# First attention: score products on 32-row groups, the value sums of four heads gathered in one bank

**Trace summary.** How to read it: one execution, slowest core, us unless ns; L and a number is a source line. 1 busy time by engine, 2 the same in 40 slices (tenths; PEclk the granted TensorE clock), 3 DMA queues, 4 the chain that set the end, 5 groups by cost and what they waited for, 6 DMA issues and landing times. The chain is left out here.

```text
span 3698.6 us, 74718 instructions
## 1 busy us (share of the span) xinstructions
PE 3026.3 (82%) x22307; PEld 2223.6 (60%) x22339; DVE 2118.0 (57%) x5013; ACT 1587.1 (43%) x3405; POOL 623.8 (17%) x609
## 2 busy tenths in 40 slices
PE   2999999999688477379986756968639999999999
PEld 0333333433476433156754545857529999999999
DVE  7888888887364378742155450164555555555554
ACT  1787877878422233132323323513333333333332
POOL 4011110100001166521031041075220000000000
PEclk9999999999899799669997577988869999999999
DMA  5123233131501100031113013431130000000000
GB/s 184 34 92 98 90 94 95 55 93 42 171 20 30 32 24 20 4 133 48 57 50 123 0 66 113 140 91 56 46 103 1 6 6 6 0 6 6 6 6 6
DMA packets 219439, 208.09 MB, mean 56 GB/s; under 512 B 43843, under 2 KB 199136, under 8 KB 219126
## 3 DMA queue, kind: packets, MB, share of 16 engines
q1 hardware_dynamic: 210038, 180.62, 15.9%
q0 software_dynamic: 9216, 25.12, 2.0%
HBM read 130.17 MB, written 79.04 MB: 57 GB/s over the span
## 5 line engine op out<-in xcount | busy, mean ns | idle before, releaser
L675 DVE TENSOR_REDUCE l0a_mx<-l0a_ps_a 128x4 f32<-128x1024 f32 x512 | 610.6, 1219 | 137.3 <-PE l0a_ps_a L537 118.5
L629 ACT ACTIVATE l0a_pr<-l0a_ps_e 128x512 f32<-128x512 f32 x1024 | 601.1, 597 | 132.4 <-PE l0a_ps_e L547 110.1
L547 PE MATMUL l0a_ps_e<-l0a_q,l0a_k 128*128 128x256 bf16 x2048 | 401.3, 280 | 33.1 <-issue 22.7
L3328 DVE SCALAR_TENSOR_TENSOR l3f_sg<-l3f_sg,l3f_wt,l3f_ps_u 128x96 f32<-128x96 f32 x1024 | 252.9, 308 | 303.9 <-ACT l3f_sg L920 303.9
L547 PEld LDWEIGHTS l0a_ps_e<-l0a_q,l0a_k 128*128 128x128 bf16 x2048 | 161.6, 99 | 357.6 <-ACT l0a_pr L629 202.7
L920 ACT ACTIVATE l3f_sg<-l3f_ps_g 128x384 f32<-128x384 f32 x256 | 125.9, 492 | 568.5 <-PE l3f_ps_u L833 568.1
L537 PE MATMUL l0a_ps_a<-l0a_k,l0a_q 128*128 128x512 bf16 x1024 | 323.8, 400 | 10.0 <-DVE l0a_mx L675 8.5
L561 PE MATMUL l0a_ps_o<-l0a_pr,l0a_v 128*5 128x256 f32 x4096 | 316.0, 382 | 2.4 <-ACT l0a_raw L635 0.7
L833 PE MATMUL l3f_ps_g<-l3e_gate,l3f_xt 128*128 128x384 f32 x1536 | 315.9, 340 | 0.0
L833 PE MATMUL l3f_ps_u<-l3e_up,l3f_xt 128*128 128x384 f32 x1536 | 309.4, 335 | 0.0
L833 PE MATMUL l3f_ps_y<-l3e_down,l3f_ht 128*128 128x256 f32 x1536 | 306.0, 295 | 1.2 <-DVEq L985 1.2
(11 more groups left out here) (535 smaller groups left out, 5279.9 us busy)
## 6 DMA issues: line engine op xcount, KB each, us to landing
l0a_q<-l0a_qs SPq DMA_DIRECT2D x128, 96.0 KB
l0a_k<-l0a_ks SPq DMA_DIRECT2D x128, 96.0 KB
slots_in<-zero SPq DMA_DIRECT2D x1, 10240.0 KB, 33.0
l2e_xi<-slots_in SPq DMA_DIRECT2D x80, 128.0 KB, 2.0
slots_out<-l2e_yo SPq DMA_DIRECT2D x80, 128.0 KB, 1.7
l3w_raw<-l_grouped SPq DMA_DIRECT2D x16, 384.0 KB, 3.8
wbuf<-in_L_ffn_W_dram SPq DMA_DIRECT2D x4, 1408.0 KB, 12.4
l0a_ks<-l0a_kp SPq DMA_DIRECT2D x6, 768.0 KB, 3.3
```

The costliest lines, as they stand in the source:

```text
L547: ins = nc.tensor.matmul(ps_e[g % 2][:, c, :], k_sb[s][:, g, i, c * P:(c + 1) * P], q_sb[s][:, i, :], start=True, stop=True)
L629: nc.scalar.activation(pr[(i % 2) * G + g][:], ps_e[g % 2][:], ACT.Exp).then_inc(e_done, 1)
L675: nc.vector.tensor_reduce(mx[:, :, 2 * gp:2 * gp + 2, i], ps_a[gp][:], AX.X, ALU.max).then_inc(a_free, 1)
L3328: c.step(nc.vector.scalar_tensor_tensor(h[:, cols], sg[:, cols], w.wt[u][:, k:k + 1], ps[:, cols], ALU.mult, ALU.mult))
```

**Old kernel.**

- time, median of 3 runs (lowest, highest): 3702.47 us (3700.43, 3703.36)
- span of the profiled execution: 3698.6 us
- busy in the span: PE, DVE, ACT, POOL: 3026.3, 2118.0, 1587.1, 623.8 us
- first product of `l0a` starts: 64.3 us
- first instruction of the next stage's statistics (line 183) starts: 969.2 us
- L675, maxima of `ps_a`, whole kernel: x512, mean 1219 ns
- L629, exponentials, whole kernel: x1024, mean 597 ns
- L629 between 463 and 739 us: 331 of 32 per tile, so 10.3 tiles in 276 us: 26.7 us per tile
- L696 reciprocal, L698 product, L691 sum (DVE), once per tile, mean: 1743, 535, 413 ns
- L635, copy of the value sums (ACT), four per tile, mean: 597 ns

**Computes.**

```python
def _L0_xattn_ref(qkv, y):
    N_HEADS = 16
    bs, width, length = qkv.shape          # 64, 64, 256
    ch = width // N_HEADS                  # 4
    q = qkv.reshape(bs * N_HEADS, ch, length)
    k = v = y.reshape(bs * N_HEADS, ch, -1)
    scale = 1.0 / math.sqrt(math.sqrt(ch))
    weight = jnp.einsum('bct,bcs->bts', q * scale, k * scale)
    weight = jax.nn.softmax(weight, axis=-1)
    a = jnp.einsum('bts,bcs->bct', weight, v)
    return a.reshape(bs, -1, length)

x = x + _L0_xattn_ref(_layernorm(x, axis=-1), ctx_2048)
```

**Patch.** The score products of both passes use only the 24 (26) rows of their own group, so that no zeroed blocks are needed, and products of `pass_e` and `pass_a` alternate between two groups. The value products have 20 stationary columns, taken as a window of a zero-padded band, so that four heads add up in one PSUM region, each in its own five rows; a tile's sums are then copied once and not four times. Both value products of a head step, which stood behind groups 1 and 3, now stand behind group 1. GpSimd takes over the product with the reciprocal and the sum with x; VectorE keeps the reciprocal and the statistics, and takes the sums of a tile one tile later.

```diff
+    PACK = 4
+    CELL = CH + 1
+    LEAD = (PACK - 1) * CELL
+    BAND = LEAD + PACK * CELL
...
-        zero2 = st.sb("zero2", [2, I, W], BF16)
         one2 = st.sb("one2", [2, I, W], BF16)
-        v5 = [st.sb(f"v5{u}", [P, 2, HT, CH + 1]) for u in range(2)]
+        v5 = [st.sb(f"v5{u}", [P, 2, HT, BAND]) for u in range(2)]
         q_sb = [st.sb(f"q{s}", [P, I, W], BF16) for s in range(QUAD)]
-        k_sb = [st.sb(f"k{s}", [P, G, I, W], BF16) for s in range(QUAD)]
+        k_sb = [st.sb(f"k{s}", [P, I, W], BF16) for s in range(QUAD)]
...
-                    sp.wait_ge(stacks_zero, QUAD)
-                    sp.wait_ge(made, 8)
+                    sp.wait_ge(made, 9)
                     for s in range(QUAD):
                         for g in range(G):
                             r0 = ROWS * g + KR
-                            sp.dma_start(k_sb[s][r0:r0 + 2, g], one2[:]).then_inc(ones_in, 16)
+                            sp.dma_start(k_sb[s][r0:r0 + 2], one2[:]).then_inc(ones_in, 16)
...
-                    nc.gpsimd.memset(zero2[:], 0.0).then_inc(made, 1)
                     nc.gpsimd.memset(one2[:], 1.0).then_inc(made, 1)
                     for u in range(2):
-                        nc.gpsimd.memset(v5[u][:, :, :, CH:CH + 1], 1.0).then_inc(made, 1)
+                        nc.gpsimd.memset(v5[u][:], 0.0).then_inc(made, 1)
+                    pool.wait_ge(made, 7)
+                    for u in range(2):
+                        nc.gpsimd.memset(v5[u][:, :, :, LEAD + CH:LEAD + CELL], 1.0).then_inc(made, 1)
...
-                    for s in range(1, QUAD):
-                        nc.gpsimd.memset(k_sb[s][:].bitcast(U32), 0).then_inc(stacks_zero, 1)
-                    pool.wait_ge(made, 8)
+                    pool.wait_ge(made, 9)

                 @block.vector
                 def _(vec):
                     prepare(vec, env)
                     c = Chain(vec, stat_steps)
-
-                    for s in range(QUAD):
-                        c.step(nc.vector.memset(q_sb[s][:].bitcast(U32), 0))
-                    c.step(nc.vector.memset(k_sb[0][:].bitcast(U32), 0))
-                    c.join()
-                    vec.sem_inc(stacks_zero, 1)
...
-        raw = [st.sb(f"raw{u}", [P, I, W]) for u in range(2)]
+        raw = [st.sb(f"raw{u}", [P, 2, W]) for u in range(2)]
...
-        o_num = [st.dram(f"o_num{u}", [HT, CH, W]) for u in range(2)]
-        o_den = [st.dram(f"o_den{u}", [HT, 1, W]) for u in range(2)]
+        o_rows = [st.dram(f"o_rows{u}", [HT, CELL, W]) for u in range(2)]
...
-                        for dst, src in ((q_sb[s][rows], qs), (k_sb[s][rows, g], ks)):
+                        for dst, src in ((q_sb[s][rows], qs), (k_sb[s][rows], ks)):
                             sp.dma_start(dst, src[bass.ds(r, 1), I * CH * g:I * CH * (g + 1), :, s]
                                          .rearrange("o (i c) e w -> (o c e) i w", i=I)).then_inc(qk_loaded[s], 16)
-                        r0 = ROWS * g + KR
-                        sp.dma_start(q_sb[s][r0:r0 + 2], zero2[:]).then_inc(qk_loaded[s], 16)
...
-                    at(sp, o_free, 4 * t + 5)
+                    at(sp, o_free, t + 2)
                     at(sp, nd_loaded[u], ND * h + 1)
                     for g in range(G):
-                        heads = slice(I * g, I * g + I)
-                        sp.dma_start(o_num[u][heads].rearrange("i c w -> c i w"), raw[u][ROWS * g:ROWS * g + CH]).then_inc(o_stored[u], 16)
-                        sp.dma_start(o_den[u][heads].rearrange("i o w -> o i w"), raw[u][ROWS * g + CH:ROWS * g + CH + 1]).then_inc(o_stored[u], 16)
+                        heads = o_rows[u][I * g:I * g + I]
+                        sp.dma_start(heads.rearrange("(k j) c w -> (j c) k w", k=2), raw[u][ROWS * g:ROWS * g + PACK * CELL]).then_inc(o_stored[u], 16)
                     at(sp, o_stored[u], NO * h + NO + 1, alone=True)
                     at(sp, res_done, t + 1)
-                    sp.dma_start(num[u][:], o_num[u].rearrange("h c w -> (h c) w")).then_inc(nd_loaded[u], 16)
-                    sp.dma_start(den[u][:], o_den[u].to_broadcast([HT, CH, W])).then_inc(nd_loaded[u], 16)
+                    sp.dma_start(num[u][:], o_rows[u][:, 0:CH, :]).then_inc(nd_loaded[u], 16)
+                    sp.dma_start(den[u][:], o_rows[u][:, CH:CELL, :].to_broadcast([HT, CH, W])).then_inc(nd_loaded[u], 16)
...
+                def residual(t, h, u):
+                    at(pool, den_inverted, t + 1)
+                    xt = flat(env.x[:, bass.ds(t, 1), :])
+                    c.link(nc.gpsimd.tensor_tensor(num[u][:], num[u][:], den[u][:], ALU.mult))
+                    c.link(nc.gpsimd.tensor_tensor(xt, xt, num[u][:], ALU.add))
+                    pool.sem_inc(res_done, 1)
...
-                def pass_a(t, r, s, i, gp):
-
-                    if i == 0 and gp == 0:
+                def pass_a(t, r, s, i, g, c):
+
+                    if i == 0 and g == 1 and c == 0:
                         at(pe, qk_loaded[s], NQK * r + NQK)
-                    at(pe, a_free, 16 * t + 2 * i + gp + 1)
-                    for c in range(2):
-                        ins = nc.tensor.matmul(ps_a[gp][:, c], q_sb[s][:, i, c * P:(c + 1) * P],
-                                               k_sb[s][:, 2 * gp:2 * gp + 2, i, :], start=True, stop=True)
-                    ins.then_inc(a_ready, 1)
-
-                def pass_e(t, r, s, i, g):
-
-                    if i == 0 and g == 0:
+                    if g % 2 == 1 and c == 0:
+                        at(pe, a_free, 16 * t + 2 * i + g // 2 + 1)
+                    rows = slice(ROWS * g, ROWS * g + KR)
+                    ins = nc.tensor.matmul(ps_a[g // 2][:, g % 2, c], q_sb[s][rows, i, c * P:(c + 1) * P], k_sb[s][rows, i, :],
+                                           start=True, stop=True)
+                    if g % 2 == 0 and c == 1:
+                        ins.then_inc(a_ready, 1)
+
+                def pass_e(t, r, s, i, g, c):
+
+                    if i == 0 and g == 0 and c == 0:
                         at(pe, m_loaded[s], NM * r + NM + 1)
-                    at(pe, e_done, G * (I * t + i) + g + 1)
-                    for c in range(2):
-                        ins = nc.tensor.matmul(ps_e[g % 2][:, c, :], k_sb[s][:, g, i, c * P:(c + 1) * P], q_sb[s][:, i, :],
-                                               start=True, stop=True)
-                    ins.then_inc(e_ready, 1)
+                    if c == 0:
+                        at(pe, e_done, G * (I * t + i) + g + 1)
+                    rows = slice(ROWS * g, ROWS * g + KR + 2)
+                    ins = nc.tensor.matmul(ps_e[g % 2][:, c, :], k_sb[s][rows, i, c * P:(c + 1) * P], q_sb[s][rows, i, :],
+                                           start=True, stop=True)
+                    if c == 1:
...
-                    if i % 2 == 0 and c == 0:
-                        at(pe, o_free, 4 * t + i // 2 + 1)
+                        at(pe, o_free, t + 1)
                     if c == 0:
                         at(pe, e_done, G * (I * t + i) + G + 2)
+                    j = i % PACK
+                    band = slice(LEAD - CELL * j, LEAD - CELL * j + PACK * CELL)
                     for g in range(G):
-                        ins = nc.tensor.matmul(ps_o[ROWS * g:ROWS * g + CH + 1, i % 2, :], v5[u][:, c, I * g + i, :],
-                                               pr[(i % 2) * G + g][:, c, :], start=(c == 0), stop=(c == 1), skip_group_check=True)
+                        ins = nc.tensor.matmul(ps_o[ROWS * g:ROWS * g + PACK * CELL, i // PACK, :], v5[u][:, c, I * g + i, band],
+                                               pr[(i % 2) * G + g][:, c, :], start=(j == 0 and c == 0), stop=(j == PACK - 1 and c == 1),
+                                               skip_group_check=True)
...
-                            pass_e(t, r, s, i, g)
-                            if g % 2 == 0 and ahead:
-                                pass_a(t + AHEAD, r2, s2, i, g // 2)
-                            if g % 2 == 1 and i:
-                                values(t, u, i - 1, g // 2)
-                            elif g % 2 == 1 and s:
-                                values(t - 1, 1 - u, I - 1, g // 2)
+                            for c in range(2):
+                                pass_e(t, r, s, i, g, c)
+                                if ahead:
+                                    pass_a(t + AHEAD, r2, s2, i, g ^ 1, c)
+                            if g == 1 and i:
+                                for c in range(2):
+                                    values(t, u, i - 1, c)
+                            elif g == 1 and s:
+                                for c in range(2):
+                                    values(t - 1, 1 - u, I - 1, c)
...
-                def take_o(t, h, u, k):
-                    if k == 0:
-                        at(act, o_stored[u], NO * h + 1)
-                    at(act, av_done, I * t + 2 * k + 4)
```

(115 more changed lines are left out.)

**Predicted.** TensorE bounds the kernel before; after the change the ring of waits keeps a step at 3.04 us. 3702 minus 36 (tiles) minus 12 (preparation) gave 3654 us; predicted 3655 us, range 3590 to 3725.

**Effect.** The kernel now needs 7.0% more time.

The changed kernel takes 3962.48 us (median of 4 runs, 3960.67 to 3965.70), against 3702.91 us before (4 runs): a ratio of 1.0703, 95% interval 1.0688 to 1.0718. It is 260 us slower. The profiled execution has a span of 3959.6 us.

The account below looks back on a forecast made before the run.

Parts of the forecast that it names:

- the ring of waits: In each head step, a chain from value products through scores and exponentials to the next value products; 3.04 us, as now.
- TensorE's own need per step: In each head step of the first attention, TensorE's work falls from 3.04 us to near 2.0 us.
- The slow way named: 32-row matmuls don't stream together; scores blocks grow 0.15 to 0.25 us, tile 27.5 us or more, about 3720 us; slower 0.27.
- 1.2 us off each tile's 26.7: In the first attention, a tile falls to 25.5 us; over 30 tiles this saves 36 us.
- Streaming together: Score products of both passes on different 32-row groups overlap, saving half of the score streaming, 0.85 us per step.
- The one place for both value products: Both value products between scores of groups 1 and 2, with two score banks, keep a step at 3.04 us.
- 0.7 us per tile for waits on the copied sums and the reciprocal: Per tile of the first attention, one wait takes about 0.7 us off the gain.
- The preparation: Ahead of the loop, 10.4 us of GpSimd memsets go; with the dropped zero copies some 12 us saved.

**Why the prediction was wrong.**

**The main cause.** The change cuts the score products from all 128 rows to 24 and 26, and with that TensorE stays at 1.2 GHz through the whole stage. The transposes, which the change left alone, went from a median of 231 to 314 ns, score products from a mean of 280 to 408. With the 128-row products put back, in their old order and with their old preparation, the kernel took 3745.6 us against 3962.5, which is 217 of the 260 us, and the transposes had a median of 243 ns. With useless products on all 128 rows added to the changed kernel, it took 3838.1 us, 124 us less in spite of more work, and the same 32-row products took 281 ns; with the same useless products on 24 rows it took 4357.6 us, and they stayed at 406 to 409 ns. These last two kernels differ in nothing but those rows. And with nothing added, in the kernel that only has its value products at two places again, the same 32-row product took 0.28 us in a moment at the high clock and 0.39 us after it. Whether the number of rows counts by itself, or something that goes with it, stays open.

**The step that failed** was the size of TensorE's terms in the ring of waits. The prediction followed a chain from one pair of value products to the next: a score bank is freed, the scores ahead of the value products take 0.31 us, both value products 0.98, the next scores until ScalarE starts 0.43, two exponentials 1.25, in all 3.04 us. The ring was there, and its sum was right at the clock of before: with 128-row products it measured 3.05 us. But every term that TensorE streams had been read from rows at 2.4 GHz (clock 1.00 between 603.11 and 606.15 us) and carried over to other products without asking what keeps that clock. At 1.2 GHz the scores ahead of the values took 0.55 us, the values 1.85, the next scores 0.64, beside 1.08 for the exponentials and 0.06 for the freed bank. A step then has 4.18 us, and a tile of eight steps 35.0 us instead of the 25.5 that were forecast. TensorE's own need per step, put near 2.0 us, was twice that: 3.92 us with the value products at two places, where the ring no longer bound it. The slow way named, that 32-row products don't stream together, was not what happened: pairs start within 0.01 us and follow one another after 0.2 us, or 0.11 us once the clock is high. Only its direction was right; the size it gave (3720 us) was far too small.

**The rest of the change brought no gain either.** The prediction took 1.2 us off each tile's 26.7. With the 128-row products and the old preparation put back, and the clock high again, a tile took 28.3 us and the kernel 43 us more than before. But for moments, no run has 32-row products at the high clock without added work, so what they would give there stays open.

**What TensorE's busy share hid.** Before, it was busy for 263 of 276 us, and after for 254: hardly a change, while a tile took a third longer. The Trainium skill, "TensorE: Matmul & The Clock Gate", section "What's actually happening", says that the slow state is the default and that activity releases it. The trace agrees for the start of the stage before: its first 128-row products have 603 ns from 68 to 84 us and 384 ns from 100 us on. In the changed kernel the clock stayed low with TensorE 92% busy, and with the value products at two places the column read 0.51 with TensorE 95% busy. So in these kernels being busy did not bring the clock up for good, and here the measurement decides.

**The clock of 1.00 in the profile after** was no reading of a fast clock. In the kernel before the same column has 1.00 over products of 603 ns from 68 to 84 us, and then 0.50 over products just as slow from 88 to 96 us. The same page of the Trainium skill, in "Seeing it yourself", warns that the trace's events of this gate can be unreliable and that they should be checked against something else. Here the durations are that check.

**Streaming together.** The prediction counted on score products of the two passes overlapping when they are of different groups. The Trainium skill, "TensorEngine Tiling (Array Packing)", section "Key Properties", says that tiles operate independently and in parallel; the starts of 605.20 and 605.21 us agree. It saved nothing at the low clock. As an estimate, four pairs take some 0.85 us at 0.21 us each, and the same eight products one after another at the 0.11 us of the high clock would take as long.

**The one place for both value products** was seen as the limit, and rightly so, but was taken to cost nothing against before. With the value products back at two places and all else as changed, the kernel took 3907.1 us, 55 us less. With the 128-row products back as well, the two places gave 23 us (3745.6 to 3722.4), and TensorE's waits for VectorE's maxima fell from 39.3 to 17.0 us between 120 and 880 us. The prediction allowed 0.7 us per tile for waits on the copied sums and the reciprocal, and nothing for these: 39.3 us over 26.8 tiles is 1.5 us, nearly all of the 1.6 us by which that kernel's tile is longer than the one before.

**What held.** The preparation: some 12 us were predicted, and the first product starts 10.4 us earlier (53.9 for 64.3 us). The small VectorE operation that had taken 11.08 us beside GpSimd's memsets takes 0.93 us.

**What to carry to other kernels.**

Before cutting a product to fewer rows of TensorE, ask what the clock will do: products that stream two at a time at half the clock have won nothing, and all the other products of the stage, transposes and fp32 ones too, get slower with them. Read the clock from the duration of an instruction that the change doesn't touch, not from the busy share, and not from the clock column ahead of its first record. A ring of waits predicted from durations holds only at the clock at which they were read.

**What the runs showed of the hardware.**

- In the changed kernel TensorE, 92% busy (253.6 of 276 us) with 24- and 26-row bf16 products and fp32 products of 20 columns, stayed at 1.2 GHz for some 1100 us: the bf16 transposes had 314 to 316 ns from 74 to 1150 us. Four 128-row products of 512 columns per head step brought the mean clock between 120 and 880 us to 0.93; with four 24-row ones the bf16 transposes stayed at 314 ns.
- Even 128-row products didn't raise it for good at once: before, with TensorE busy for about 3.5 of each 4 us on the modelled ends (76 to 80 and 88 to 92 us), they were slow from 64.8 us until about 96 us, but for a short spell at about 85 us, where two bf16 transposes had 231 ns.
- At 1.2 GHz a 20-column fp32 value product has 629 ns, at 2.4 GHz 390 ns, against 382 ns with 5 columns: 15 more stationary columns cost next to nothing in its duration.
